# One spread matmul in place of two, and attention and channel mix as one pipeline of eight groups

**Profiler page.** The page is one execution under the profiler, slowest core; times in us unless marked ns, Lnnn a source line. Parts: engine busy times, 40 slices in busy tenths (PEclk is TensorE's granted clock), DMA queues, the critical chain, the costliest instruction groups (busy, mean ns, idle before and its releaser), DMA issues.

```text
span 1320.7 us, 17176 instructions
## 1 busy us (share of the span) xinstructions
PE 996.8 (75%) x6058; PEld 754.4 (57%) x6058; DVE 1058.5 (80%) x1420; ACT 865.6 (66%) x1504; POOL 944.3 (71%) x509
## 2 busy tenths in 40 slices
PE   5789889899899899898898887635364454987472
PEld 2466666666766766776676665634352233666362
DVE  6599999998999999999998999988028998565611
ACT  3799998998998998998998987241223233332130
POOL 3399899898998998998898997957443232334633
PEclk9899999999999999999999988755586866987576
DMA  5224433323422322322322224131121000000115
GB/s 150 73 89 115 127 91 103 129 82 111 122 88 78 93 87 78 94 85 79 95 82 82 88 86 133 39 128 37 61 82 41 0 0 0 1 1 17 41 57 143
DMA packets 76566, 101.92 MB, mean 77 GB/s; under 512 B 7256, under 2 KB 40920, under 8 KB 76096
## 3 DMA queue, kind: packets, MB, share of 16 engines
q1 hardware_dynamic: 73408, 94.46, 23.6%
q0 software_dynamic: 3072, 6.36, 1.4%
HBM read 85.49 MB, written 15.30 MB: 76 GB/s over the span
## 4 chain that ended last, share of the span: by engine, by line
DVE 35%; PE 30%; issue 16%; POOL 9%; ACT 8%; DMA 2%; POOLq 0%; SPq 0%; DVEq 0%; ACTq 0%
DVE r L1303 12%; DVE PS L1298 7%; PE PS L673 4%; PE PS L637 4%; PE PS L614 4%; POOL dispatched L403 3%; DVE rows_out L552 3%; PE PS L683 2%; DVE stats L535 2%; PE PS L393 2%; ACT wo L799 2%; POOL wi L970 2%; PE PS L687 2%; DVE work L1384 2%; PE PS L382 2%
## 5 line engine op out<-in xcount | busy, mean ns | idle before, releaser
L970 POOL TENSOR_TENSOR wi<-r,work 128x1024 f32<-128x1024 f32 x256 | 602.5, 2368 | 85.5 <-DVE r L1303 80.5
L1303 DVE TENSOR_TENSOR_SCAN r<-wo,PS 128x1024 f32<-128x1024 f32 x256 | 576.4, 2279 | 24.9 <-PE PS L614 20.4
L637 PEld LDWEIGHTS PS<-ident,wi 128*128 128x128 f32 x2048 | 238.8, 143 | 81.6 <-issue 68.9
L637 PE MATMUL PS<-ident,wi 128*128 128x128 f32 x2048 | 272.2, 277 | 3.8 <-POOL wi L970 3.8
L815 ACT ACTIVATE work<-work,bT 128x256 f32<-128x256 f32 x508 | 215.3, 496 | 0.2
L799 ACT ACTIVATE wo<-work,acols 128x510 f32<-128x510 f32 x256 | 168.3, 710 | 9.3 <-DVE r L1303 6.9
L614 PE MATMUL PS<-ident,work 128*128 128x128 f32 x1016 | 139.9, 283 | 38.3 <-DVE r L1303 38.3
L799 ACT ACTIVATE wo<-x,acols 128x510 f32<-128x510 f32 x256 | 167.4, 710 | 1.9 <-DVE x L1285 1.3
L614 PEld LDWEIGHTS PS<-ident,work 128*128 128x128 f32 x1016 | 117.8, 145 | 48.0 <-DVE r L1303 47.4
L673 PE MATMUL PS<-xT,w_misc 128*128 128x512 f32 x256 | 121.7, 601 | 1.7 <-ACT xT L572 1.7
L546 POOL TENSOR_TENSOR rstd<-var,minus_half 128x8 f32<-128x8 f32 (+1 forms) x24 | 54.7, 2281 | 95.2 <-DVE var L541 95.2
(11 more groups left out here) (191 smaller groups left out, 1716.2 us busy)
## 6 DMA issues: line engine op xcount, KB each, us to landing
work<-c_rows SPq DMA_DIRECT2D x256, 256.0 KB, 3.2
x<-x_in SPq DMA_DIRECT2D x8, 512.0 KB, 5.8
combined<-slots SPq DMA_DIRECT2D x4, 1024.0 KB, 6.0
r<-combined SPq DMA_DIRECT2D x8, 512.0 KB, 6.1
dispatched<-slots SPq DMA_DIRECT2D x2, 1040.0 KB, 7.2
work<-dispatched SPq DMA_DIRECT2D x8, 260.0 KB, 3.5
wi<-wi_in SPq DMA_DIRECT2D x1, 2048.0 KB, 8.6
wo<-wo_in SPq DMA_DIRECT2D x1, 2048.0 KB, 13.1
```

Of the source, the lines that this page charges most:

```text
L637: last = nc.tensor.matmul(y4[:, i, h, :], hC[:, s % RING, UT * h + P * i:UT * h + P * i + P], ident[:], start=False, stop=(n == STATE - 1 ...
L970: nc.gpsimd.tensor_tensor(halves_of(hC[:, s % RING]), halves_of(hs[:, s % RING]), Cs[:, s % C_RING, :].rearrange("p (h t) -> p h t", h=1). ...
L1303: nc.vector.tensor_tensor_scan(hs[:, s % RING, way], dA[:, s % RING, way], flat(X[s % 2])[:, way], 0.0, ALU.mult, ALU.add).then_inc(sem("m ...
```

**Old kernel.**

- time, median of 3 runs: 1322.75 us (1321.11 to 1323.17)
- profiled execution: its time, its span: 1322.54 us, 1320.7 us
- mean granted TensorE clock: 0.869 of full speed
- busy: TensorE, VectorE: 996.8 us (75%), 1058.5 us (80%)
- busy: ScalarE, GpSimd: 865.6 us (66%), 944.3 us (71%)
- spread matmul (L620), 128 x 512: 258, mean 388 ns
- scan (L1303); multiplication ahead of it (L1298): 256, mean 2279 ns; 129, mean 1215 ns

**Computes.**

```python
x = x + mamba_both_ways(_layernorm(x))      # 256 inner channels, 16 states, forward and backward scan
x = x + moe(_layernorm(x))                  # 8 experts, top 1
x = x + block_b(_layernorm(x))              # below
x = x + moe(_layernorm(x))                  # the same weights again

def block_b(x):
    x = _ln(x, ln1_g, ln1_b)
    xm = mix(x)                                      # x, its neighbours in time, per-channel weights
    k = exp(minimum(xm @ Wk.T, 60)); v = xm @ Wv.T; r = xm @ Wr.T
    # scan over time: y = (a + eu*k*v) / (b + eu*k);  a = ed*a + k*v;  b = ed*b + k
    x = x + (sigmoid(r) * y) @ Wo.T
    x = _ln(x, ln2_g, ln2_b)
    xm = mix(x)
    return x + sigmoid(xm @ Fr.T) * (square(relu(xm @ Fk.T)) @ Fv.T)
```

**Change tried.** In a spread step only one matmul writes, into the first half of the bank pair, and VectorE reads it for both halves; it writes the second half first. Attention and channel mix become one loop of 18 slots over groups; a group is in stage n of it in slot (group + n). The three norms (before attention, before channel mix, before the router) have their scale and offset applied by ScalarE tile by tile, where VectorE did it. Both time scans of a group run as one instruction over numerator and denominator side by side, and the reciprocal follows the statistics of other groups. Sigmoid is written as 0.5 (1 + tanh(x / 2)). Half of the squares go from VectorE to ScalarE. The sum of x and its transposed norm is accumulated by TensorE. In the diff, lines taken away are shown only where they are short.

```diff
+APPLY3, MIX3, WKV, OUT3, APPLY4, MIX4, VALUE, ADD, TOKENS = 1, 2, 3, 4, 5, 6, 7, 8, 9
+LOGITS, PLACE = TOKENS + 1, TOKENS + 2
+SLOTS_B = GROUPS + TOKENS + 1
...
+        axm = ring(0, 2)
+        kk = [work[:, 1024 + 4 * (T + 1) * i:1024 + 4 * (T + 1) * (i + 1)].rearrange("p (m t) -> p m t", t=T + 1)
+              for i in range(3)]
+        kvS = [v[:, 0:2, 1:] for v in kk]
+        kS = [v[:, 2:4, 1:] for v in kk]
+        rS = ring(4108, 2)
+        fxm = ring(5132, 3)
+        k2 = work[:, 6668:10764].rearrange("p (b i t) -> p b i t", b=2, i=FT)
+        sg = ring(10764, 2)
+        ab = work[:, 11788:12816]
         wsq = w_misc[:, 0:640].rearrange("p (w n) -> p w n", w=5)
...
+        def done(i, stage):
+            return min(max(i - stage + 1, 0), GROUPS)
...
+        def pool_rstd_in(pool, name, g, which):
+            pool.wait_ge(sem(f"{name}_var"), g + 1)
+            nc.gpsimd.tensor_tensor(rstd[:, which, tiles_in(g)], var[:, which, tiles_in(g)],
+                                    minus_half[:, which, 0:TG], ALU.pow).then_inc(sem(f"{name}_rstd"), 1)
+        def dve_shift(dve, name, g, which):
+            dve.wait_ge(sem(f"{name}_rstd"), g + 1)
+            nc.vector.scalar_tensor_tensor(out=shift[:, which, tiles_in(g)], in0=mv[:, tiles_in(g), 0], scalar=-1.0,
+                                           in1=rstd[:, which, tiles_in(g)], op0=ALU.mult, op1=ALU.mult).then_inc(
+                sem(f"{name}_shift"), 1)
+        def act_apply(act, name, src, g, which):
+            act.wait_ge(sem(f"{name}_shift"), g + 1)
+            for j in range(TG * g, TG * g + TG):
+                last = nc.scalar.activation(tokn[:, j, :], src[:, j, :], ACT.Identity,
+                                            scale=rstd[:, which, j:j + 1], bias=shift[:, which, j:j + 1])
+            last.then_inc(sem(f"{name}_out"), 1)
+        def act_from_bank(act, name, scale, bias, g):
+            act.wait_ge(sem(f"{name}_in"), g + 1)
+            nc.scalar.activation(xT[:, seqs_in(g), PAD:PAD + T], by_seq(PS[:, 0, :]), ACT.Identity, scale=scale,
+                                 bias=bias).then_inc(sem(f"{name}_out"), 1)
+        def act_mix(act, turned, name, xm, tm, g):
+            act.wait_ge(sem(turned), g + 1)
+            nc.scalar.activation(by_seq(xm), xT[:, seqs_in(g), PAD:PAD + T], ACT.Copy, scale=tm).then_inc(
+                sem(name), 1)
+        def pe_turn_in(pe, name, g):
+            pe.wait_ge(sem(f"n{name[1]}_out"), g + 1)
+            for i in range(TG):
+                last = nc.tensor.transpose(PS[:, 0, D * i:D * i + D], tokn[:, TG * g + i, :], ident[:])
+            last.then_inc(sem(f"{name}_in"), 1)
         def dve_apply(dve, name, src, dst, q, which):
...
-                for h in range(HALVES):
-                    last = nc.tensor.matmul(X[s % 2][:, h, :], sel[:, n, :], parts[:, u % 2, :], start=True, stop=True)
+                last = nc.tensor.matmul(X[s % 2][:, 0, :], sel[:, n, :], parts[:, u % 2, :], start=True, stop=True)
...
+                    for i in range(SLOTS_B):
+                        if i + 1 < GROUPS:
+                            combine(pool, nc.gpsimd.tensor_tensor, 0, (i + 1) // 2, tiles_in(i + 1), "x_pool")
+                        if in_slot(i, WKV):
+                            g = i - WKV
+                            pool.wait_ge(sem("b_num"), g + 1)
+                            pool.wait_ge(sem("b_th1"), g + 1)
+                            nc.gpsimd.tensor_tensor(kvS[g % 3], kvS[g % 3], by_seq(rS[g % 2]), ALU.mult).then_inc(
                                 sem("b_gated"), 1)
+                        if in_slot(i, ADD):
+                            pool_rstd_in(pool, "e1", i - ADD, slice(0, 2))
+                        if in_slot(i, 0):
+                            pool_rstd_in(pool, "n3", i, 1)
+                        if in_slot(i, MIX4):
+                            g = i - MIX4
+                            pool.wait_ge(sem("b_relu"), FT * g + 2)
                             nc.gpsimd.tensor_tensor(k2[:, g % 2, 0:2], k2[:, g % 2, 0:2], k2[:, g % 2, 0:2],
                                                     ALU.mult).then_inc(sem("b_sqp"), 1)
+                        if in_slot(i, WKV):
+                            g = i - WKV
+                            pool.wait_ge(sem("b_gated"), g + 1)
+                            pool.wait_ge(sem("b_rec"), g + 1)
+                            nc.gpsimd.tensor_tensor(kvS[g % 3], kvS[g % 3], kS[g % 3], ALU.mult).then_inc(
+                                sem("b_sy"), 1)
+                        if in_slot(i, OUT3):
+                            pool_rstd_in(pool, "n4", i - OUT3, 0)
+                        if i >= PLACE and (i - PLACE) // 2 < QUARTERS:
+                            first = TG * (i - PLACE)
+                            pool_put(pool, 1, range(first, first + TG if i + 1 < SLOTS_B else TILES))
...
+            for i in range(SLOTS_B):
+                if in_slot(i, APPLY3):
+                    act_apply(act, "n3", x, i - APPLY3, 1)
+                if in_slot(i, ADD):
+                    g = i - ADD
+                    act.wait_ge(sem("b_fv"), g + 1)
+                    if g >= 2:
+                        act.wait_ge(sem("b_x3"), g - 1)
+                    nc.scalar.activation(sg[g % 2], PS[:, 3, :], ACT.Tanh, scale=0.5).then_inc(sem("b_gate"), 1)
+                if in_slot(i, APPLY3):
+                    act_from_bank(act, "t3", col("ln1_g"), col("ln1_b"), i - APPLY3)
+                if in_slot(i, APPLY4):
+                    act_apply(act, "n4", r, i - APPLY4, 0)
+                if in_slot(i, APPLY3):
+                    g = i - APPLY3
+                    if g >= 2:
+                        act.wait_ge(sem("b_proj"), 3 * (g - 1))
+                    act_mix(act, "t3_out", "b_xm0", axm[g % 2], col("att_tm"), g)
+                if in_slot(i, APPLY4):
+                    act_from_bank(act, "t4", col("ln2_g"), col("ln2_b"), i - APPLY4)
+                if in_slot(i, TOKENS):
+                    act_apply(act, "e1", x, i - TOKENS, 1)
+                if in_slot(i, MIX3):
+                    g = i - MIX3
+                    act.wait_ge(sem("b_proj"), 3 * g + 3)
+                    if g >= 2:
+                        act.wait_ge(sem("b_gated"), g - 1)
+                    nc.scalar.activation(rS[g % 2], PS[:, 3, :], ACT.Tanh, scale=0.5).then_inc(sem("b_th"), 1)
+                if in_slot(i, APPLY4):
+                    g = i - APPLY4
                     if g >= 3:
+                        act.wait_ge(sem("b_fv"), g - 2)
+                    act_mix(act, "t4_out", "c_xm0", fxm[g % 3], col("ffn_tm"), g)
+                if in_slot(i, OUT3):
+                    g = i - OUT3
+                    act.wait_ge(sem("b_att"), g + 1)
+                    nc.scalar.activation(r[:, tiles_in(g), :].rearrange("p t d -> p (t d)"), PS[:, 5, :],
+                                         ACT.Copy).then_inc(sem("b_x2"), 1)
+                if in_slot(i, MIX3):
+                    g = i - MIX3
+                    act.wait_ge(sem("b_min"), g + 1)
+                    nc.scalar.activation(kS[g % 3], kS[g % 3], ACT.Exp).then_inc(sem("b_exp"), 1)
+                    act.wait_ge(sem("b_th"), g + 1)
+                    nc.scalar.activation(rS[g % 2], rS[g % 2], ACT.Identity, bias=1.0).then_inc(sem("b_th1"), 1)
+                if in_slot(i, TOKENS):
+                    act_tokens(act, 1, i - TOKENS)
+                if in_slot(i, MIX4):
+                    g = i - MIX4
+                    if g >= 2:
+                        act.wait_ge(sem("b_fv"), g - 1)
+                    for j in range(FT):
+                        act.wait_ge(sem("b_fk"), FT * g + j + 1)
+                        nc.scalar.activation(k2[:, g % 2, j, :], PS[:, 5 + j % 2, :], ACT.Relu).then_inc(
+                            sem("b_relu"), 1)
+                    act.wait_ge(sem("b_relu"), FT * g + FT)
+                    nc.scalar.activation(k2[:, g % 2, 2:4], k2[:, g % 2, 2:4], ACT.Square).then_inc(sem("b_sqa"), 1)
+                if i >= LOGITS and (i - LOGITS) % 2 == 0:
+                    act_probs(act, 1, (i - LOGITS) // 2)
...
+            def hidden(i):
+                g = i - MIX4
                 pe.wait_ge(sem("c_xm"), g + 1)
+                pe.wait_ge(sem("b_x2"), done(i, OUT3))
+                for j in range(FT):
+                    if FT * g + j >= 2:
+                        pe.wait_ge(sem("b_relu"), FT * g + j - 1)
+                    mm(PS[:, 5 + j % 2, :], fk[:, P * j:P * j + P], fxm[g % 3], start=True, stop=True).then_inc(
+                        sem("b_fk"), 1)
+            def value(i):
+                g = i - VALUE
                 pe.wait_ge(sem("b_sqp"), g + 1)
+                pe.wait_ge(sem("b_sqa"), g + 1)
+                pe.wait_ge(sem("b_th"), done(i, MIX3))
                 if g >= 1:
                     pe.wait_ge(sem("b_x3"), g)
                     pe.wait_ge(sem("b_gate"), g)
+                for j in range(TG):
```

(180 more changed lines are left out.)

265 lines of the change are left out of this document (40 added, 225 removed).

**Outcome.** Run time went down by 2.5%.

The changed kernel takes 1289.24 us (median of 4 runs, 1285.89 to 1292.06) against 1321.93 us before (median of 4, 1318.47 to 1323.17). The ratio is 0.9752, with a 95% interval of 0.9729 to 0.9776: faster by 32.7 us. The profiled execution took 1286.65 us with a span of 1284.9 us.

The account below looks back on a forecast made before the run. VectorE was taken to pace the scan; in the overlapped attention and channel mix, the slower engine of each slot. The sum was 1322.75 - 10 - 35, predicted as 1278 us, range 1246 to 1310 us.

Parts of the forecast that it names:

- both terms of the sum: 10 us gained in the state-space scan and 35 us in attention and channel mix, both taken from 1322.75 us.
- One spread matmul, predicted 10 us: State-space scan: dropping one of two spread matmuls per spread step frees TensorE and shortens VectorE's waits, gaining 10 us.
- The step that failed: Scan, 100 to 870 us: most of VectorE's 7.2 us spread-matmul waits and a little of 19.6 us transpose waits return.
- VectorE's multiplication costs the same when it reads one half twice: Scan: VectorE's multiplication reads one bank half twice over the same number of elements, at the same expected cost.
- Attention and channel mix, predicted 35 us: Stage between 990 and 1240 us: the pipeline overlaps the two, taking 215 us against 250 us.
- 150 us of VectorE and 165 us of TensorE: Work estimated to remain in attention and channel mix, against 189 us and 156 us busy before; neither bound is reached.
- 10 us to fill and 70 us of attention alone: Parts of the 215 us estimate: 10 us to fill the pipeline, 70 us for slots of attention alone.
- That last term: Rest of the 215 us estimate: 60 us where both halves overlap, 75 us for the channel mix left over.
- The norms' applications taken off VectorE: Attention and channel mix: 21.4 us of applications leave VectorE's work, moved to ScalarE.
- The strongest way to the other side: In-order engines wait 3 us more in each of 18 slots: stage 269 us, time 1332 us; chance of slower 0.08.
- the bank that this rival named: The one bank through which TensorE and ScalarE hand three transposed groups, in the attention and channel mix slots.

**Why the prediction was right, and which of its terms were off.**

**The main cause.** The gain comes from overlapping attention with channel mix. With the same instructions and the stages moved so that the last group leaves attention before the first enters channel mix, the kernel took 1342.19 us: 53 us more than the changed kernel's 1289.24 us, and 19 us more than the kernel before beside it (1322.82 us). So the rest of the change, without the overlap, loses time, although one spread matmul less gains some 5 us. The prediction named the overlap and put the time at 1278 us within 1246 to 1310 us. The direction and the place were right; the gain, 32.7 us, was three quarters of the 44.75 us forecast, and both terms of the sum were too large.

**One spread matmul, predicted 10 us, measured about 5 us.** With both matmuls put back in the changed kernel the time was 1294.42 us, 5.2 us more, and the last scan starts about 5 us later in every trace with two matmuls (842.0 to 843.1 us) than with one (836.9 to 838.2 us). The step that failed took most of VectorE's 7.2 us of waits for spread matmuls, and a little of its 19.6 us for transposes into the scan's bank, as time that shorter TensorE work gives back. Of the first, 5.9 us stayed (the recurring wait, some 50 us apart, went from 0.74 to 0.53 or 0.50 us), of the second 18.5 us. The largest fall is in a third wait that the prediction had left out: VectorE's wait for the transposes behind the scan went from 9.2 to 6.2 us. TensorE was busy for 20.4 us less between 100 and 838 us, of which 13.6 us came back as more waiting for VectorE's scans. That VectorE's multiplication costs the same when it reads one half twice was right: 1213 to 1216 ns against 1215 ns.

**Attention and channel mix, predicted 35 us, measured 29.5 us.** From the landing of the first expert block's results to the last dispatch of the second, the stage fell from 269.7 to 240.2 us (242.3 us in another trace of the same stage); the estimate was 250 to 215 us over a slightly shorter stretch. The work was sized well: 150 us of VectorE and 165 us of TensorE were forecast, and they were busy for 156.6 and 157.9 us. In parts: the channel mix's first product (Fk) starts 70.8 us sooner after the landing (66.3 us in place of 137.1), its eight groups take 123.0 us from first to last start in place of 74.7, and the tail falls from 57.9 to 50.9 us. So the earlier start is the gain, and the longer slot takes most of it back: 17.6 us from group to group against 10.7 us.

The prediction added up slots, in each of which only the slower engine counted: 10 us to fill and 70 us of attention alone, where 66.3 us passed to the first Fk, then 135 us, where 173.9 us passed (some 17 of them behind its stretch). That last term was too small by about 20 us, as an estimate from these numbers. What it left out is waiting in order. Of the 48.3 us by which the eight groups lie further apart, TensorE is busy for 33.6 us and idle for 14.8 us. It waits for ScalarE to apply the norms (17.0 us in that stretch), then runs the Fk product, then the value stage (the products with Fr and Fv and those that add the norm and x), and ScalarE's next application stands in its list behind a tanh that waits for that value stage. So the spans add up instead of running beside each other. In the run without the overlap the groups were 16.3 us apart with 28.6 us of such waits. What share the added products, the finer groups and the order each have of TensorE's busy time wasn't taken apart, except for one: leaving out the product that adds x shortened a tile of the value stage by 0.22 us, which is 7.1 us for 32 tiles; the time was 1285.96 us, 3.3 us less, which its interval doesn't tell from none.

**The norms' applications taken off VectorE, counted in the sum, were no cause.** The prediction listed them as part of the gain. With them back on VectorE, which was then busy for 177.13 us in the stage in place of 156.64 us, the kernel took 1285.15 us, no slower than the 1289.24 us of the change. In the attention slots, where VectorE sets the pace, they cost 2.5 to 6.5 us (72.8 us to the first Fk product, against 70.3 and 66.3 us in two traces with ScalarE's applications); in the channel mix, where they no longer hold TensorE up on ScalarE, 6.7 to 8.9 us are gained (114.1 us against 120.8 and 123.0). The squares and the addition that left VectorE too weren't put back.

**Nor were ScalarE's table loads.** With tanh in place of sigmoid in the kernel before, its 15.3 us of table loads between 990 and 1230 us were gone and the time was 1323.99 us, ratio 1.0008 (0.9995 to 1.0022). In the new order, where ScalarE is on the chain, this wasn't tried.

**The strongest way to the other side** was 3 us more of waiting than estimated in each of 18 slots, 54 us in all, for 1332 us. Waits in order came, for the norms' applications and not for the bank that this rival named, but the stage missed the estimate by 5.5 us only (29.5 us gained in place of 35), for the start was sooner than estimated.

**What to carry to other kernels.**

When two stages with different limits are made one pipeline, estimate two things apart: how much sooner the second stage starts, and how far its groups then lie apart. The first is the gain, the second is the price, and the price here was a chain through the engines in order, not the busiest engine's time. To see what an overlap is worth, move the stage numbers apart and leave every instruction as it is.

Work that leaves the engine that sets the pace is only a gain where it doesn't land on the chain of another stage: here moving the norms' applications to ScalarE helped in attention (2.5 to 6.5 us) and hurt in channel mix (6.7 to 8.9 us).

**What the runs showed of the hardware.**

The product that adds x is two matmul records in every fourteen of a tile of the value stage. They were busy for 12.4 us in all, and at the pitch without them the 32 tiles would be 7.1 us shorter; small matmuls overlap in the records. The Trainium skill's page "Trainium Kernel Development and Optimization" (Performance Expectations) says that matmul busy time is a bad metric for how close a kernel is to roofline, because matmuls are pipelined; this trace agrees on the pipelining, with 0.39 us of records a tile against 0.22 us of chain.

VectorE's multiplication of 128 x 1024 costs the same when it reads one bank half twice and writes in place, second half first: 1213 to 1216 ns against 1215 ns.

The granted TensorE clock differs between executions of the same code. In 72 us behind attention's last scan it was 0.87 of full speed in one trace and 0.81 in another, means between the levels of 1.2 and 2.4 GHz, and the eight records of a late Fk product took 4.47 us in the one and 5.23 us in the other. Without the product that adds x it was 0.78 and 5.74 us; one such trace can't tell whether the missing work lowered it.
